# Attention two heads behind, with rounded three-pass value products and probabilities scaled on GpSimd and ScalarE

**Profile.** How to read it: one execution, slowest core, us unless ns; L and a number is a source line. 1 busy time by engine, 2 the same in 40 slices (tenths; PEclk the granted TensorE clock), 3 DMA queues, 4 the chain that set the end, 5 groups by cost and what they waited for, 6 DMA issues and landing times.

```text
span 667.2 us, 14285 instructions
## 1 busy us (share of the span) xinstructions
PE 620.2 (93%) x4107; PEld 549.5 (82%) x4108; DVE 510.6 (77%) x1703; ACT 391.8 (59%) x1127; POOL 262.2 (39%) x246
## 2 busy tenths in 40 slices
PE   8899999999989999998999999999997999999950
PEld 6688788888868888886888888888797999999940
DVE  4788788979868897986889798899688555565626
ACT  3577577757746766765676676676743444444420
POOL 4665331252153116215412621532445644444430
PEclk9899999999989999999999999999999899999995
DMA  9125100000000000000000000001013222122229
GB/s 273 59 66 140 34 1 0 5 30 1 2 26 8 0 0 32 0 0 23 12 0 0 32 0 0 29 5 33 28 46 97 73 63 63 56 63 63 64 71 335
DMA packets 34859, 30.78 MB, mean 46 GB/s; under 512 B 4880, under 2 KB 31216, under 8 KB 34800
## 3 DMA queue, kind: packets, MB, share of 16 engines
q1 hardware_dynamic: 30160, 20.51, 11.1%
q0 software_dynamic: 4352, 8.99, 4.0%
q10 hardware_dynamic: 288, 0.66, 0.3%
HBM read 17.93 MB, written 12.21 MB: 45 GB/s over the span
## 4 chain that ended last, share of the span: by engine, by line
PE 57%; issue 17%; DVE 10%; POOL 7%; DMA 4%; ACT 3%; SPq 2%; POOLq 0%; DVEq 0%
PE bank L506 10%; PE bank L510 9%; PE bank L507 9%; PE bank L774 6%; PE bank L588 6%; PE bank L604 5%; PE bank L609 5%; POOL qT L405 4%; PE bank L763 3%; DVE pr L1072 3%; POOL xs_dram L394 2%; DMA vw<-y_dram 2%; DVE pr L1059 1%; ACT pr L859 1%; PE bank L748 1%
## 5 line engine op out<-in xcount | busy, mean ns | idle before, releaser
L405 POOL TENSOR_TENSOR qT<-qT_in,qT 128x512 fp32r<-128x512 f32 x64 | 85.2, 1331 | 212.9 <-ACT qT L854 211.3
L859 ACT ACTIVATE pr<-pr,nmax 128x128 f32<-128x128 f32 (+3 forms) x256 | 142.4, 559 | 41.2 <-DVE nmax L1059 39.1
L1059 DVE CUSTOM_DVE_ANT_0 pr<-bank,cst 128x128 f32<-128x128 f32 (+3 forms) x256 | 117.2, 489 | 44.3 <-PE bank L510 36.2
L867 ACT COPY pT<-bank 128x128 f32<-128x128 f32 (+3 forms) x256 | 105.5, 423 | 77.2 <-PE bank L588 75.1
L588 PE MATMUL bank<-cst,pr 128*128 128x128 f32 x640 | 103.0, 273 | 0.9 <-ACT pT L867 0.5
L1072 DVE TENSOR_SCALAR pr<-pr,rinv 128x128 f32<-128x128 f32 (+3 forms) x256 | 101.5, 441 | 2.3
L481 POOL DMA_INDIRECT y_dram<-pr,wgu_in x72 | 69.3, 963 | 78.4 <-ACT pr L956 74.9
L604 PE MATMUL bank<-pT,vw 128*128 128x384 f32 (+2 forms) x384 | 94.8, 383 | 0.0
L604 PEld LDWEIGHTS bank<-pT,vw 128*128 128x128 f32 x384 | 71.1, 190 | 24.1
L588 PEld LDWEIGHTS bank<-cst,pr 128*128 128x128 f32 x640 | 78.6, 140 | 14.0 <-issue 3.9
L506 PE MATMUL bank<-kT,qT 128*128 128x256 f32 (+2 forms) x192 | 80.6, 420 | 1.6 <-POOL qT L405 1.1
(11 more groups left out here) (156 smaller groups left out, 1238.0 us busy)
## 6 DMA issues: line engine op xcount, KB each, us to landing
wgu_in<-xs_dram SPq DMA_DIRECT2D x72, 65.0 KB, 1.9
x_all<-L_attn_x SPq DMA_DIRECT2D x8, 256.0 KB, 5.4
pT<-y_dram SPq DMA_DIRECT2D x4, 512.0 KB, 5.2
vw<-y_dram SPq DMA_DIRECT2D x4, 512.0 KB, 8.5
out<-x_all SPq DMA_DIRECT2D x8, 256.0 KB, 6.4
wgu_in<-L_ffn_Wg SPq DMA_DIRECT2D x9, 176.0 KB, 2.3
wgu_in<-L_ffn_Wu SPq DMA_DIRECT2D x9, 176.0 KB, 2.5
wd_sb<-L_ffn_Wd SPq DMA_DIRECT2D x2, 576.0 KB, 6.8
```

The costliest lines, as they stand in the source:

```text
L405: pool.tensor_tensor(qT[1][:, h % 2, :], qT_in[:, h % 2, :], qT[0][:, h % 2, :].bitcast(F32), ALU.subtract).then_inc(pool_ql, 1)
L859: act.activation(p, p, ACT.Exp, bias=nmax[:, h % 2, qt:qt + 1], scale=-1.0, accum_out=rsum[:, h % 2, qt:qt + 1]).then_inc(act_p, 1)
L867: act.copy(pT[:, h % 2, 0:qt + 1, qt * 128:(qt + 1) * 128], t_bank[qt % 2][:, 0:(qt + 1) * 128].rearrange("p (k q) -> p k q", q=128)).then ...
L1059: dve.tensor_tensor_reduce(out=pr[:, h % 2, PR[qt]:PR[qt + 1]], in0=s_bank[qt], in1=cst[:, C_MASK + T - w:C_MASK + T], scale=-SCALE, scala ...
```

**Old kernel.**

| what | value |
|---|---|
| median of 3 launches | 668.39 us (667.53 to 668.66) |
| profiled execution | 669.21 us, span 667.2 us, granted clock 0.978 of full speed |
| busy in the span | PE 620.2 us, VectorE 510.6, ScalarE 391.8, GpSimd 262.2 |
| one batch of attention (208 to 267 us) | PE busy 58.21 of 59.00 us, VectorE 51.06, ScalarE 40.51, GpSimd 20.50 |
| next batch (267 to 326 us) | PE busy 55.67 of 59.00 us, VectorE 48.39, ScalarE 38.03, GpSimd 20.56 |
| GpSimd, rest of the queries (128x512) | 1,331 ns each, 64 of them |
| GpSimd, scatter to `xs_dram` | 980 ns each, 64 of them |
| GpSimd, conversion of 128x704 | 819 ns each, 9 of them |
| end of attention, then the experts | at about 500 us; 167 us |

**Task.**

```python
xn = layernorm(x)
q = xn @ Wq + bq + pe              # 8 heads of 128
k, v = xn @ Wkv + bkv; k = k + pe  # one head
scores = where(causal, q @ k.T / sqrt(128), min)
x = x + (softmax(scores) @ v) @ Wo
xn = layernorm(x)
p = softmax(xn @ Wr); take the top 2 of 9, weights renormalised
x = x + sum over the 2 experts of weight * (silu(xn @ Wg) * (xn @ Wu)) @ Wd
```

**Change tried.**

- The values are kept as rounded high and low parts (`vwh`, `vwl`) for the first two blocks of 128 keys and as float32 (`vw23`) for the other two. They all go through one bank, eight products of 512 columns spread over steps 0 to 5, where before all eight stood in step 0.
- The probabilities are transposed into three groups instead of four: keys 0 to 127 (512 columns), 128 to 255 (384 columns), and the last two blocks together (384 columns). The first two groups become a rounded part (ScalarE, `pTh`) and its rest (VectorE, `pTl`).
- The product of a head (`attend`) is three rounded passes for each of the first two key blocks and float32 for the others, and comes one step later: step s has the scores of head s, the transposes of head s-1 and the products of head s-2.
- VectorE takes the reciprocals only. GpSimd scales the blocks of queries 0, 1 and 2 by a broadcast operand, ScalarE the block of queries 3.
- GpSimd both rounds the queries and forms their rest; ScalarE rounded them before.
- The work for the batches before and after is placed in other steps: both halves of the choice of experts in step 6, the placing and the keys and rest of the next batch in step 7. GpSimd scatters in steps 0, 1 and 2.
- Some buffers share other memory, and the padding rows are written earlier.

```diff
-VW_ORDER = [(0, 0), (1, 0), (0, 1), (1, 1), (2, 0), (2, 1), (3, 1), (3, 0)]
+VW_ORDER = [(0, 0), (0, 2), (0, 1), (0, 3), (1, 0), (1, 2), (1, 1), (1, 3)]
 # GpSimd
-            def query_rest(b, h):
-                pool.wait_ge(act_qh, 8 * b + h + 1)
+            def query_parts(b, h):
+                pool.wait_ge(dve_q, 8 * b + h + 1)
+                pool.tensor_copy(qT[0][:, h % 2, :], qT_in[:, h % 2, :]).then_inc(pool_qh, 1)
+                pool.wait_ge(pool_qh, 8 * b + h + 1)
                 pool.tensor_tensor(qT[1][:, h % 2, :], qT_in[:, h % 2, :], qT[0][:, h % 2, :].bitcast(F32),
                                    ALU.subtract).then_inc(pool_ql, 1)
+            def normalise(b, h):
+                pool.wait_ge(dve_ri, 16 * b + 2 * h + 1)
+                for qt in range(QT - 1):
+                    p = pr[:, h % 2, PR[qt]:PR[qt + 1]]
+                    pool.tensor_tensor(p, p, rinv[:, h % 2, qt:qt + 1].broadcast_to((128, (qt + 1) * 128)),
+                                       ALU.mult).then_inc(pool_pn, 1)
...
+                for s in range(H):
+                    query_parts(b, s + 1)
+                    if not early and s < 3:
+                        dispatch(b - 2, 3 * s, min(3 * s + 3, SCATTERS))
+                    if early and b == 0 and s > 0:
+                        split_expert(s - 1)
...
+                    normalise(b, s)
 # TensorE
+            def attend(b, h, part):
+                if part == 0:
+                    pe.wait_ge(dve_pTl, 16 * b + 2 * h + 2)
...
+                    for kt in range(2):
+                        o, w = o_bank[:, kt * 128:T], slice(h * D, (h + 1) * D)
+                        p = slice(at, at + T - kt * 128)
+                        pe.matmul(o, vwh[:, kt, w], pTh[:, h % 2, p], start=(h == 0 and kt == 0), stop=False)
+                        pe.matmul(o, vwl[:, kt, w], pTh[:, h % 2, p], start=False, stop=False)
+                        pe.matmul(o, vwh[:, kt, w], pTl[:, h % 2, p], start=False, stop=False)
+                        at += T - kt * 128
+                else:
+                    pe.wait_ge(act_pT, 24 * b + 3 * h + 3)
+                    pe.matmul(o_bank[:, 256:T], vw23[:, 0, h * D:(h + 1) * D], pT23[:, h % 2, 0:256],
+                              start=False, stop=False)
+                    pe.matmul(o_bank[:, 384:T], vw23[:, 1, h * D:(h + 1) * D], pT23[:, h % 2, 256:384],
+                              start=False, stop=(h == H - 1)).then_inc(pe_av, 1)
...
                 for s in range(H):
+                    for qt in range(QT):
+                        scores(b, s, qt, odd)
+                    if s in (0, 1, 3, 4, 5):
+                        values(b, {0: 0, 1: 2, 3: 4, 4: 6, 5: 7}[s], first)
...
+                    transposes(*one, 0)
+                    transposes(*one, 1)
+                    attend(*two, 0)
+                    transposes(*one, 2)
+                    attend(*two, 1)
+                    if s in (0, 1, 3):
+                        values(b, {0: 1, 1: 3, 3: 5}[s], first)
...
+                    if s < H - 2:
                         queries(b, s + 2)
 # ScalarE
+            def normalise(b, h):
+                act.wait_ge(dve_ri, 16 * b + 2 * h + 2)
+                p = pr[:, h % 2, PR[QT - 1]:PR[QT]]
+                act.activation(p, p, ACT.Copy, scale=rinv[:, h % 2, QT - 1:QT]).then_inc(act_pn, 1)
...
+                    exps(b, s, 0)
+                    exps(b, s, 1)
...
+                    evacuate(*one, 0)
+                    exps(b, s, 2)
+                    evacuate(*one, 1)
+                    exps(b, s, 3)
+                    evacuate(*one, 2)
+                    normalise(b, s)
 # VectorE
-                def scale(qt):
-                    p = pr[:, h % 2, PR[qt]:PR[qt + 1]]
-                    dve.tensor_scalar(p, p, rinv[:, h % 2, qt:qt + 1], None, ALU.mult).then_inc(dve_pn, 1)
+            def inverse(b, h, q0, q1):
+                dve.wait_ge(act_p, 32 * b + 4 * h + q1)
+                dve.reciprocal(rinv[:, h % 2, q0:q1], rsum[:, h % 2, q0:q1]).then_inc(dve_ri, 1)
+            def weights_rest(b, h, j):
+                dve.wait_ge(act_pT, 24 * b + 3 * h + j + 1)
+                at, n = ((0, 512), (512, 384))[j]
+                dve.tensor_tensor(pTl[:, h % 2, at:at + n], t_bank[(3 * h + j) % 2][:, 0:n],
+                                  pTh[:, h % 2, at:at + n].bitcast(F32), ALU.subtract).then_inc(dve_pTl, 1)
...
+                    queries(b, s + 1)
                     for qt in range(QT):
                         masked(b, s, qt)
+                    weights_rest(*one, 0)
+                    inverse(b, s, 0, 3)
+                    weights_rest(*one, 1)
+                    inverse(b, s, 3, 4)
```

More of the change, by code:

```diff
@@ L241, in block_kernel @@
         a_bank, b_bank = bank[6], bank[7]
-        wvo_bank = [t_bank[0], b_bank]
+        wvo_bank = t_bank
         def k_bank(b):
-            return bank[2] if isinstance(b, int) and b == 0 else a_bank
+            return bank[2] if isinstance(b, int) and b == 0 else b_bank
         def r_bank(b):
@@ L416, in body @@
             def body(b, last):
[L418 to L429, removed]
+                early = isinstance(b, int) and b < 2
+                for s in range(H):
+                    if s < H - 1:
+                        query_parts(b, s + 1)
+                    elif not last:
+                        query_parts(b + 1, 0)
+                    if not early and s < 3:
+                        dispatch(b - 2, 3 * s, min(3 * s + 3, SCATTERS))
+                    if early and b == 0 and s > 0:
+                        split_expert(s - 1)
+                    if early and b == 1 and s < 2:
+                        split_expert(H - 1 + s)
+                    if s == 2 and not last:
+                        rstds(b + 1, 0)
+                    if s == 3 and not (early and b == 0):
+                        rstds(b - 1, 1)
+                    if s == 3 and not early:
+                        release(b - 2)
+                    normalise(b, s)
             pool.sem_inc(rows_free, 1)
@@ L451, in _ @@
             pool.wait_ge(wd_zero, 1)
[L453 to L469, removed]
+            body(0, False)
+            body(1, False)
             with pool.Fori(2, B - 1) as b:
@@ L531, in project_k @@
                 if not isinstance(b, int) or b > 0:
-                    pe.wait_ge(dve_q, 8 * b)
+                    pe.wait_ge(dve_xl, b + 1)
                 pairs(k_bank(b)[:, :], cols(wk_sb, 0, D), cols(xnT, 0, T), (dve_xl, b + 1)).then_inc(pe_k, 1)
[L535 to L549, removed]
@@ L551, in queries, with values @@
-            def queries(b, h):
[L553 to L558, removed]
+            def values(b, n, first):
+                i, kt = VW_ORDER[n]
+                if n == 0:
+                    if first:
+                        pe.wait_ge(dve_xl, 1)
+                        pe.wait_ge(dve_wlo, 3)
+                    else:
+                        pe.wait_ge(dve_kT, b + 1)
+                        pe.wait_ge(dve_placed, b)
+                elif n == 4:
+                    if first:
+                        pe.wait_ge(act_vw, 4)
+                        pe.wait_ge(dve_wlo, 4)
+                    else:
+                        pe.wait_ge(dve_x2, b)
+                elif n == 7:
+                    if first:
+                        pe.wait_ge(dve_vw, 4)
+                    else:
+                        pe.wait_ge(act_xn2T, b)
+                else:
+                    pe.wait_ge(*{1: (dve_vw, 4 * b + 1), 2: (act_vw, 8 * b + 2), 3: (dve_vw, 4 * b + 2),
+                                 5: (dve_vw, 4 * b + 3), 6: (act_vw, 8 * b + 6)}[n])
+                pairs(b_bank[:, :], cols(xnT, kt * 128, (kt + 1) * 128),
+                      cols(wvo_sb, i * 512, (i + 1) * 512)).then_inc(pe_vw, 1)
@@ L559, in queries @@
+            def queries(b, h):
+                if not (isinstance(b, int) and b == 0 and h == 0):
                     pe.wait_ge(dve_q, 8 * b + h)
@@ L566, in scores @@
                 if qt == 0:
+                    if not (isinstance(b, int) and b == 0 and h == 0):
+                        pe.wait_ge(dve_negs, 32 * b + 4 * h)
                     pe.wait_ge(dve_q, 8 * b + h + 1)
@@ L577, in scores, with transposes @@
                 ins.then_inc(pe_s, 1)
[L579 to L583, removed]
-                else:
[L585 to L588, removed]
+            def transposes(b, h, j):
+                first = isinstance(b, int) and b == 0 and h == 0
+                if j == 0:
+                    pe.wait_ge(pool_pn, 24 * b + 3 * h + 3)
+                if first and j < 2:
+                    pe.wait_ge(dve_wlo, 4)
+                elif j == 1:
+                    pe.wait_ge(act_pT, 24 * b + 3 * h)
+                else:
+                    pe.wait_ge(dve_pTl, 16 * b + 2 * h + (1 if j == 2 else 0))
+                blocks = [(kt, qt) for kt in ((0,), (1,), (2, 3))[j] for qt in range(kt, QT)]
```

(176 more changed lines are left out.)

165 lines of the change are left out of this document (85 added, 80 removed).

**Forecast.** Attention was taken as bounded by product work plus stalls between TensorE and VectorE. Savings of 5 to 6 us, about 3 kept in each of seven batches: 668 minus 20 is 648 us, 8 in 10 within 625 to 674.

**After the run.** The kernel now needs 3.7% more time.

| | before | after |
|---|---|---|
| median of 4 launches | 667.96 us | 692.42 us (691.62 to 693.91) |
| ratio to before, 95% interval | | 1.037 (1.0352 to 1.0389) |
| span and granted clock of the profiled execution | 667.2 us, 0.978 | 690.5 us, 0.975 |

What follows compares the result with a forecast made beforehand.

Steps and rivals of the forecast that it cites:

- TensorE's product falls from 2.2 to 1.85 us a head, 0.35 less.: Attention stage, probability-times-value product: six rounded passes about 1.2 us plus float32 rest about 0.65, saving 2.8 us a batch.
- VectorE gets 0.5 us a head less, 4 us a batch.: Attention stage: VectorE loses four 441 ns scalings, 1.76 us a head, and gains two subtractions, 0.69 and about 0.55 us.
- GpSimd needs over 7 us in the steps with scatters against 6.5 of TensorE.: Three steps holding scatters: GpSimd gains 2.8 us a head, 4.2 with its subtraction, so exceeds TensorE's some 6.5 us.
- Two heads behind hides most of the chain through GpSimd: Attention steps: running the products two heads behind was to hide most of the chain through GpSimd; no separate size given.
- VectorE's routing work, bunched in the last two steps, takes back half.: Last two steps of a batch: bunched VectorE routing was expected to take back half.
- Net 5 to 6 us less a batch, about 3 kept in seven batches, nothing in the first.: Both engines 5 to 6 us less; first batch gains nothing because GpSimd also splits expert weights there; 20 us in all.
- The way to a slower kernel: a loop through GpSimd that is 1 us a step too long, about 690 us.: Head-to-head loop through GpSimd's scaling, 1 us over TensorE's work for 64 steps: about 690 us; slower overall given 0.19.
- VectorE is nearly full, so taking load from it helps.: Attention stage, batch of eight heads, 59 us: VectorE busy about 50 us, TensorE about 57, each stalling on the other.

**Why the prediction was wrong.**

The forecast was 648 us, faster; measured were 692.4 us, 24.5 us slower than before.

**The main cause of the outcome.** GpSimd's new multiplications, 116.3 us of them, hold up additions and multiplications of VectorE on SBUF when the two meet. Four kinds of VectorE operations whose code the change left alone became 18.6 us longer in all (the addition to 128x4 numbers went from 170 to 580 ns), and TensorE waits behind VectorE's queue: 42.0 us, against 6.2 for the scaling itself. With the multiplications left out, the four were short again and the kernel took 674.1 us, 18.4 less. With the same multiplications made on a buffer that nobody waits for, it took 699.1, and TensorE's idle time stayed (85.6 us against 84.6): so it is the work beside VectorE, not its place in the chain, that costs. That VectorE's lateness is the way on which the cost reaches TensorE is read from these waits; no run held up VectorE alone. In a part of a step the meeting can be seen directly: an addition that started at 400.51 us ended at 401.48, with GpSimd's run that ended at 401.45, and 4 us later TensorE stood 1.43 us for the subtraction at the end of VectorE's queue, of which the hold-up is at most 0.8. The trace agrees here with the Trainium skill, "SBUF — State Buffer", "Who interferes with whom", which says that VectorE and GpSimd share one pair of ports under an exclusive lock, that VectorE contends for it in its two-port modes and with two inputs in SBUF, and that the loser stops altogether.

**The second cause.** The three groups of transposes share two banks, so the third waits, within the same step, for VectorE's subtraction of the first: 28.6 us of TensorE's idle time. With the third group in the bank of the queries the kernel took 684.8 us, 7.6 less. With both changes it took 665.5, 0.9967 of before (0.9940 to 0.9994): with the bank apart, leaving out the multiplications is still worth 19.3 us (684.8 to 665.5). The two account for the loss.

Point by point:

- *TensorE's product falls from 2.2 to 1.85 us a head, 0.35 less.* Right in kind, too large: one head measured 1.98, so about 0.2, and TensorE is busy 14.3 us less in the whole kernel instead of the 22 that the forecast implied. With the product back in float32, and the subtractions gone, TensorE was busy 9.3 us more.
- *VectorE gets 0.5 us a head less, 4 us a batch.* The subtractions came out as put (79.5 us in the kernel), but the scalings overlap each other and filled 101.5 us, not the 112.9 of 256 times 441 ns, so the exchange is worth 22.0 us and not some 32. Of that VectorE's busy time kept only 7.5 us, as the four kinds of operations that meet GpSimd grew by 18.6; with the multiplications left out it fell by 25.9 (510.6 to 484.7). This is the step that failed: GpSimd's load was summed by itself (its scaling was put at 2.2 us a head, measured 1.9), and nothing was reckoned for what it does to VectorE. The two had met in the kernel before too: there an addition to 128x8 integers took 1,007 ns, and in six of eight cases ended with GpSimd's rest of a query; it takes 164 now.
- *GpSimd needs over 7 us in the steps with scatters against 6.5 of TensorE.* By the measured means it is 6.8 us (three scalings 1.91, the two query parts 1.91, three scatters 2.97), and harmless: TensorE waited for the scaling only 6.2 us and for GpSimd's query parts 0.8.
- *Two heads behind hides most of the chain through GpSimd.* It does: taking the scaling out of the chain, with its work kept, gained nothing. But the change also put VectorE's subtraction between two groups of transposes of the same step, and the forecast did not see that two banks cannot hold three groups without that wait.
- *VectorE's routing work, bunched in the last two steps, takes back half.* The bunching shows: step 7 takes 8.6 us and step 0 9.3, against 7.1 for step 1 with the same two value products as step 0. With the multiplications left out and the third group in the bank of the queries they still took 9.1 and 7.7 us. No run moved the routing, so its price is not shown.
- *Net 5 to 6 us less a batch, about 3 kept in seven batches, nothing in the first.* The 2.8 us of TensorE and 4 of VectorE are savings of two engines that work side by side, and the forecast does not say how they make 5 to 6 of time. It came out the other way round: the first batch became 5.6 us shorter (57.6 to 52.0), and a later one 3.2 longer (57.3 to 60.5).
- *The way to a slower kernel: a loop through GpSimd that is 1 us a step too long, about 690 us.* The time of this rival, 692.4 measured, came out by luck: its mechanism did not. With nothing waiting for GpSimd's multiplications the kernel was no faster.
- *VectorE is nearly full, so taking load from it helps.* Less than it seemed: with the product back in float32, VectorE had 94.1 us less work and TensorE's idle time fell by 17.0 us; 9.3 more of TensorE's own work left 7.9 of it. What counts is where VectorE's queue stands when TensorE comes to it.

What stays open: why, with both costs gone, of the 19.6 us that TensorE has less to do (620.2 to 600.6) only about 3 arrive. Its waits then are 14.5 us for ScalarE's copy in the queries' bank, which is the price of that edit, and 5.9 for VectorE's rest of the next batch's input; it is idle for 62.7 us against 47.0 in the kernel before.

**What to carry to other kernels.**

When work moves to GpSimd, count it twice: once on GpSimd, and once as time in which VectorE's operations on SBUF may stand still; look for small VectorE operations whose mean grows although nobody edited them. An engine with room in its busy share is not free if a nearly full one shares something with it. When groups of transposes rotate through banks, ask for each group which engine frees its bank, and how much work stands before that in the engine's own queue in the same step.

**What the runs showed of the hardware that was not expected.**

- VectorE's held operation did not come in between GpSimd's multiplications. With the multiplications on the buffer that nobody waits for, one started at 272.80 us, while GpSimd was in the last 0.1 us of an operation on 128x4 numbers; GpSimd's multiplications followed at 272.89, 273.25 and 273.82, and it ended at 274.67, after the third: 1.87 us instead of 0.17. The Trainium skill, "SBUF — State Buffer", "Who interferes with whom", has the lock held for one instruction; here a run of operations that follow each other without a gap held VectorE off for all of them. In the kernel after, the longest of these additions took 1.46 us, also until the third multiplication ended.
- Only operations on SBUF were longer, and not all of them: reciprocals (164 ns mean before, 166 after) and the statistics of the norms (280 and 280) kept their time. So did the masks, which read a bank (489 and 484).
- GpSimd's multiplication with a broadcast operand is faster than one with two full operands: 616 ns for 128x256 where the one addition of two tiles of that shape took 744. For 128x128 there is little in it, 446 against 461.
- When the kernel's loop turns, VectorE has a pause of about 3 us in which it waits for nothing that the profile shows, in the kernel before (3.1 us) as after (3.2).
